# Integer softmax: ScalarE makes the two quotients and the clipped sum, VectorE rounds, GpSimd keeps only tiny passes

## The chip, the cores and the metric

The kernel is one program on one core of a Trainium2 chip. The time is that of the whole program in microseconds (us), the median of several executions. A profile of one more execution gives the durations that are used below. The engines are TensorE (PE), VectorE (DVE), ScalarE (ACT) and GpSimd (POOL).

## The reference, cut to what matters

The model is a tower of four layers on 4 pictures of 256 tokens with 192 features. The change touches one stage of nine, the attention with integers (12 heads, 16 features each). Its softmax works on integer scores, one row of 256 per token and head:

```python
def _int_softmax(x_int, sf, output_bit=8, n=15):
    x_int = x_int - jnp.max(x_int, axis=-1, keepdims=True)
    x_int = x_int + _floor_ste(x_int / 2.0) - _floor_ste(x_int / 16.0)
    x0 = jax.lax.stop_gradient(jnp.floor(-1.0 / sf))
    x_int = jnp.maximum(x_int, n * x0)
    q = _floor_ste(x_int / x0)
    r = x_int - x0 * q
    exp_int = jnp.clip(_floor_ste((r / 2.0 - x0) * jnp.exp2(n - q)), 0.0, None)
    esum = jnp.minimum(jnp.sum(exp_int, axis=-1, keepdims=True), 2.0 ** 31 - 1.0)
    factor = _floor_ste((2.0 ** 31 - 1.0) / esum)
    exp_int = _floor_ste(exp_int * factor / 2.0 ** (31 - output_bit + 1))
    return (exp_int, 1.0 / 2.0 ** (output_bit - 1))
```

The probabilities are then multiplied with the values of their head.

## The kernel before, in words

The stages run one after the other. Inside `integer_softmax_attention` the 48 pairs of picture and head are worked in 24 groups of two. A group is four blocks of 128 rows by 256 scores, so one VectorE pass over a group is 128x1024. Each engine has its own program, a loop over the groups g that is written out by hand; an engine runs its instructions in the order written, and counters (semaphores) hold it where it needs another's result. Nothing is scheduled by a planner.

For one group the steps are these. TensorE makes the scores S in PSUM (two buffers, by g % 2). VectorE takes the row maxima (`maxima`, L2710). ScalarE subtracts them and writes integers DI (`differences`, L2652). VectorE shifts DI right by one and by four (`shifts`, L2717 and L2718), and GpSimd adds the first and subtracts the second (L2695, L2698) into XN. VectorE clips XN and makes the integer quotient Q and a power of two POW (`quotient`, L2723 to L2729). Then it makes the exponentials in X with two passes that have two tensor inputs (L2733, L2734), rounds them down with two more (L2735, L2736), sums them (L2737) and turns the four sums in each partition into factors with five tiny instructions (L2738 to L2744); all that is `exponentials`. ScalarE multiplies X by the factor (`scale`, L2659), VectorE rounds that to the probabilities PR (`probabilities`, L2751). TensorE transposes PR into T, ScalarE copies T to PT (`copy_out`, L2667), TensorE multiplies PT with the values into O, and ScalarE reads O out after every second group (`read_out`, L2673).

On VectorE the helper `then` makes an instruction signal a counter and makes the engine wait for it before the next one starts. In its loop VectorE has three groups in hand: the maxima and shifts of g, the quotient and exponentials of g - 1, the probabilities of g - 2.

Of the kernel before, what the change touches and what calls it, by code (L numbers as in the profile page):

```python
# [15 lines left out]
I32 = mybir.dt.int32  # L16
# [2549 lines left out]
def integer_softmax_attention(nc, c, Q8, V, OT, x0_neg2, x0_inv, x0_15, x0_neg):  # L2566
# [4 lines left out]


# [5 lines left out]
    with ExitStack() as ctx:  # L2578
# [3 lines left out]
        DI = sbuf(nc, ctx, "DI", [P, 2, ROWS, SEQ], I32)  # L2582
        HALVED = sbuf(nc, ctx, "HALVED", [P, ROWS, SEQ], I32)
        SIXTEENTH = sbuf(nc, ctx, "SIXTEENTH", [P, ROWS, SEQ], I32)
        XN = sbuf(nc, ctx, "XN", [P, 2, ROWS, SEQ], I32)
# [5 lines left out]
        total = sbuf(nc, ctx, "total", [P, ROWS])  # L2591
        factor = sbuf(nc, ctx, "factor", [P, 2, ROWS])
        round_up = sbuf(nc, ctx, "round_up", [P, 1])
        s = ctx.enter_context(stage_semaphores(
            nc, "bias_made scores_in max_done diff_done shifted x_half x_done clipped step factor_done scaled "
            "probs_done turned copied out_in out_read"))
# [3 lines left out]
        def _(pe):  # L2600
            def scores(g):
                if g >= 2:
                    pe.wait_ge(s["diff_done"], ROWS * (g - 1))
# [30 lines left out]

            for g in range(n + 3):
                if g < n:
                    scores(g)
                for i in (2 * (g - 2), 2 * (g - 2) + 1):
                    if 0 <= i < n_pairs:
                        turn(i)  # L2640
                    if 1 <= i <= n_pairs:
                        values(i - 1)

        @block.scalar
        def _(act):
            def differences(g):
                act.wait_ge(s["max_done"], g + 1)
                if g >= 2:
                    act.wait_ge(s["shifted"], 2 * (g - 1))
                    act.wait_ge(s["x_half"], g - 1)  # L2650
                for r in range(ROWS):
                    nc.scalar.activation(DI[:, g % 2, r, :], S[g % 2][:, r, :], ACT.Identity,  # L2652
                                         bias=neg_max[:, g % 2, r:r + 1]).then_inc(s["diff_done"], 1)

            def scale(g):
                act.wait_ge(s["bias_made"], 1)
# [18 lines left out]

            for g in range(n + 2):
                if g < n:
                    differences(g)
# [9 lines left out]
        @block.gpsimd  # L2688
        def _(pool):
            pool.memset(round_up[:, :], -0.5 + 2.0 ** -18).then_inc(s["bias_made"], 1)  # L2690
            for g in range(n):
                pool.wait_ge(s["shifted"], 2 * (g + 1))
                if g >= 2:
                    pool.wait_ge(s["clipped"], g - 1)
                nc.gpsimd.tensor_tensor(XN[:, g % 2, :, :], DI[:, g % 2, :, :], HALVED[:, :, :], ALU.add  # L2695
                                        ).then_inc(s["x_half"], 1)
                pool.wait_ge(s["x_half"], g + 1)
                nc.gpsimd.tensor_tensor(XN[:, g % 2, :, :], XN[:, g % 2, :, :], SIXTEENTH[:, :, :], ALU.subtract  # L2698
                                        ).then_inc(s["x_done"], 1)

        @block.vector
        def _(dve):
# [10 lines left out]
            def shifts(g):  # L2713
                dve.wait_ge(s["diff_done"], ROWS * (g + 1))
                if g >= 1:
                    dve.wait_ge(s["x_done"], g)
                ts(HALVED[:, :, :], DI[:, g % 2, :, :], 1, None, ALU.arith_shift_right).then_inc(s["shifted"], 1)  # L2717
                ts(SIXTEENTH[:, :, :], DI[:, g % 2, :, :], 4, None, ALU.arith_shift_right  # L2718
                   ).then_inc(s["shifted"], 1)
# [12 lines left out]
            def exponentials(g, x):  # L2732
# [5 lines left out]
                then(ts(total[:, :], total[:, :], 2.0 ** 31, None, ALU.min))  # L2738
                then(nc.vector.reciprocal(total[:, :], total[:, :]))
                then(ts(total[:, :], total[:, :], 2.0 ** 31, -0.5 + 2.0 ** -18, ALU.mult, ALU.add))  # L2740
                then(ts(total[:, :], total[:, :], ROUND, ROUND, ALU.add, ALU.subtract))
# [200 lines left out]
```

## Time and profile before

| | |
|---|---|
| median of 3 runs | 5287.28 us (5283.96 to 5310.97) |
| the profiled execution's own time | 5290.4 us |
| its span in the profile | 5288.7 us |
| VectorE busy over the span | 3769.7 us (71%) |
| ScalarE busy over the span | 2547.1 us (48%) |
| GpSimd busy over the span | 2680.8 us (51%) |

The shares over the whole span mix nine stages with different limits. The stage that is changed takes only 4131.7 to 4557.9 us of the span, and is read by itself. In a row of the timeline the first number is the start of an instruction in us from the span's start and the second its duration; "x4" merges four instructions in a row; the brackets at the end give how long the engine had been idle before it and what released it.

### The profile page before, as it was taken

To read this page: it belongs to the slowest core of one execution; us is meant where nothing else is said; L and a number is where in the kernel's file an instruction comes from. 1 tells how busy PE (TensorE), PEld (TensorE's weight loads), DVE (VectorE), ACT (ScalarE), POOL (GpSimd) and SP (SyncE) were. 2 spreads that over 40 slices of the span, in tenths; PEclk is the share of its full clock that TensorE was granted. 3 is DMA by queue.
4 is the path that set the end of the run, shared out by engine and by line. 5 is a ranking of instruction groups with operands and counts; after the bars stand their busy time and mean duration, and the time that the engine had idled before them with its cause. 6 is when DMAs were issued, how large, how long until landed. Compare 5 with 4: busy or idle time off the path is not lost. (4 is left out here: it accounts for less than half of the span.)

```text
span 5288.7 us, 39649 instructions
## 1 busy us (share of the span) xinstructions
PE 4110.3 (78%) x12103; PEld 2003.5 (38%) x12103; DVE 3769.7 (71%) x2899; ACT 2547.1 (48%) x4461; POOL 2680.8 (51%) x1264
## 2 busy tenths in 40 slices
PE   2598988989888989898989879696986111499795
PEld 1133333333333333333333334392545000279452
DVE  0299999999999999999999964403313899622263
ACT  0466676767676767666766653332011222212242
POOL 4178788888888888888787850111000233111000
PEclk9899999999999999999999988897575555599896
DMA  1223232323232232223232310070010000139100
GB/s 43 88 78 142 73 135 80 133 77 115 105 108 102 101 119 94 116 85 135 82 128 85 135 48 1 22 230 26 0 54 10 0 0 0 27 100 254 33 1 9
DMA packets 94975, 419.46 MB, mean 79 GB/s; under 512 B 18811, under 2 KB 39732, under 8 KB 58508
## 3 DMA queue, kind: packets, MB, share of 16 engines
q1 hardware_dynamic: 86292, 402.00, 22.2%
q0 software_dynamic: 5792, 8.30, 0.5%
q10 hardware_dynamic: 2680, 6.62, 0.5%
q8 instruction: 99, 1.62, 0.1%
q14 instruction: 112, 0.92, 0.1%
HBM read 400.87 MB, written 16.01 MB: 79 GB/s over the span
## 5 line engine op out<-in xcount | busy, mean ns | idle before, releaser
L832 POOL TENSOR_TENSOR H<-H,CR 128x2048 f32<-128x2048 f32 x352 | 1591.6, 4529 | 352.7 <-DVE H L892 352.4
L892 DVE TENSOR_TENSOR_SCAN H<-DA,DB 128x2048 f32<-128x2048 f32 x384 | 1696.8, 4419 | 83.0 <-PE Y L715 74.9
L715 PE MATMUL Y<-H,ident 128*128 128x512 f32 x3072 | 1457.0, 626 | 99.8 <-POOL H L832 99.8
L767 ACT ACTIVATE DA<-DT,A 128x512 f32<-128x512 f32 x1536 | 974.6, 710 | 148.4 <-DVE H L892 147.2
L715 PEld LDWEIGHTS Y<-H,ident 128*128 128x128 f32 x3072 | 609.3, 202 | 945.4 <-issue 785.6
L879 DVE TENSOR_TENSOR DB<-DTUP,BR 128x2048 f32<-128x2048 f32 x384 | 882.2, 2297 | 83.6 <-ACT DTUP L775 62.3
L419 PE MATMUL R<-FO,WIN 96*128 96x512 f32 x792 | 371.4, 605 | 37.8 <-ACT G L467 32.8
L436 PE MATMUL R<-U,DG 128*128 128x508 f32 (+3 forms) x792 | 356.6, 593 | 7.9 <-ACT U L427 7.9
L2618 PE MATMUL T<-ident_b,PR 128*128 128x128 bf16 x192 | 29.0, 307 | 355.4 <-DVE PR L2751 355.4
L419 PEld LDWEIGHTS R<-FO,WIN 96*128 96x128 f32 x792 | 149.6, 192 | 244.0 <-issue 176.9
L436 PEld LDWEIGHTS R<-U,DG 128*128 128x128 f32 x792 | 148.2, 190 | 205.9 <-issue 174.7
L2690 POOL MEMSET round_up<- 128x1 f32 x1 | 0.1, 98 | 431.6 <-POOLq L52 431.6
L2695 POOL TENSOR_TENSOR XN<-DI,HALVED 128x1024 int32<-128x1024 int32 x24 | 78.5, 3270 | 246.6 <-DVE SIXTEENTH L2718 246.6
L1485 PE MATMUL R<-XF,WU 96*128 96x128 f32 x1656 | 198.2, 280 | 4.0 <-DMA WU<-s_up 1.7
L343 POOL TENSOR_TENSOR DTU<-DTU,G 128x512 f32<-128x512 f32 x97 | 123.0, 1268 | 148.0 <-DVE DTU L336 148.0
L1485 PEld LDWEIGHTS R<-XF,WU 96*128 96x128 f32 x1656 | 195.4, 196 | 6.4 <-issue 3.4
L2659 ACT ACTIVATE X<-X,round_up,factor 128x256 f32<-128x256 f32 x96 | 49.7, 588 | 293.1 <-DVE factor L2744 293.1
L381 PE MATMUL R<-FO,ones 96*96 96x512 f32 x132 | 102.8, 923 | 106.6 <-ACT FO L376 106.6
L775 ACT COPY DTUP<-DTU 128x512 f32<-128x512 f32 x96 | 56.1, 585 | 264.1 <-DVE DB L879 264.1
L1310 POOL IOTA counts<- 128x64 int32 x2 | 0.4, 212 | 337.7 <-POOLq L52 337.7
L360 PE MATMUL R<-DTU,WL 128*96 128x512 f32 x132 | 78.1, 721 | 106.7 <-POOL DTU L343 106.7
L2618 PEld LDWEIGHTS T<-ident_b,PR 128*128 128x128 bf16 x192 | 16.6, 131 | 376.3 <-DVE PR L2751 366.9
(495 smaller groups left out, 6271.5 us busy)
## 6 DMA issues: line engine op xcount, KB each, us to landing
BR<-bc_rows SPq DMA_DIRECT2D x130, 1024.0 KB, 6.9
CR<-bc_rows SPq DMA_DIRECT2D x130, 1024.0 KB, 6.4
WU<-s_up SPq DMA_DIRECT2D x25, 1152.0 KB, 8.4
WD<-s_down SPq DMA_DIRECT2D x25, 576.0 KB, 5.0
WD<-a_w SPq DMA_DIRECT2D x23, 579.0 KB, 3.9
WU<-a_w SPq DMA_DIRECT2D x23, 576.0 KB, 5.0
DG<-m_diag SPq DMA_DIRECT2D x17, 768.0 KB, 4.4
WIN<-m_in SPq DMA_DIRECT2D x17, 576.8 KB, 4.7
```

The lines of the kernel that those rows point to most:

```text
L343: nc.gpsimd.tensor_tensor(DTU[:, m, half[h]], DTU[:, m, half[h]], G[:, m, half[h]], ALU.mult).then_inc(s["gated"], 1)
L360: nc.tensor.matmul(R[o][0:KP, :], wout[:, IT - 1, o * KP:(o + 1) * KP], DTU[:, IT - 1, half[g]], start=False, stop=True).then_inc(s["out_i ...
L381: ins = nc.tensor.matmul(R[0][0:KP, :], c["ones"][0:KP, 0:KP], HT[:, k, :], start=(k == 0), stop=(k == KC - 1))
L419: ins = nc.tensor.matmul(R[bank][:, :], win[:, k, m * P:(m + 1) * P], HT[:, k, :], start=(k == 0), stop=(k == KC - 1))
L436: ins = nc.tensor.matmul(r3[:, :, back:], DG[:, (TAPS - 1 - back) * IT + m, :], x3[:, :, 0:SEQ - back], start=(back == 0), stop=(back == T ...
L715: ins = nc.tensor.matmul(Y[:, :], c["ident"][:, :], H[:, v % RING, r, :], start=(n == 0), stop=(n == STATE - 1))
L767: nc.scalar.activation(DA[:, v % RING, r, :], DT[:, m, half[j % 2]], ACT.Exp, scale=A[:, t % 2, at:at + 1]).then_inc(s["da_ready"], 1)
L832: nc.gpsimd.tensor_tensor(H[:, v % RING, :, :], H[:, v % RING, :, :], CR[:, q, :, :], ALU.mult).then_inc(s["hc_done"], 1)
L879: nc.vector.tensor_tensor(DB[:, :, :], DTUP[:, :].rearrange("p (a t) -> p a t", a=1).to_broadcast([P, QROWS, HALF]), BR[:, q, :, :], ALU.m ...
L892: nc.vector.tensor_tensor_scan(H[:, v % RING, :, :].rearrange("p r t -> p (r t)"), DA[:, v % RING, :, :].rearrange("p r t -> p (r t)"), DB ...
L1485: ins = nc.tensor.matmul(R[i % NR][:, a * SLOT:(a + 1) * SLOT], WU[:, n % NW, k, column:column + P], XF[:, j % 2, k, :], start=(k == 0), s ...
L2695: nc.gpsimd.tensor_tensor(XN[:, g % 2, :, :], DI[:, g % 2, :, :], HALVED[:, :, :], ALU.add).then_inc(s["x_half"], 1)
```

## The change

ScalarE no longer writes an integer difference. From the scores it makes two fractional numbers, XA = 1.5 * d - 0.25 and XB = d / 16 - 15 / 32, where d is the score less its maximum; the products of the maximum with 1.5 and with 1/16 come from GpSimd as `offset_a` and `offset_b`, four numbers in each of the 128 partitions. Adding and subtracting 1.5 * 2^23 (ROUND) on VectorE rounds to a whole number: one pass does it to XB, and one pass with two tensor inputs does it to XA and subtracts XB. So the two integer shifts on VectorE and the two integer passes on GpSimd are gone. The last rounding step of the exponentials, the clip at zero and the sum are now one ScalarE instruction for each block (Relu with a sum as second output). The loops are ordered anew.

```diff
-                nc.gpsimd.tensor_tensor(XN[:, g % 2, :, :], DI[:, g % 2, :, :], HALVED[:, :, :], ALU.add
-                                        ).then_inc(s["x_half"], 1)
-                pool.wait_ge(s["x_half"], g + 1)
-                nc.gpsimd.tensor_tensor(XN[:, g % 2, :, :], XN[:, g % 2, :, :], SIXTEENTH[:, :, :], ALU.subtract
-                                        ).then_inc(s["x_done"], 1)
+                pool.wait_ge(s["max_done"], g + 1)
                 if g >= 2:
-                    pool.wait_ge(s["clipped"], g - 1)
+                    pool.wait_ge(s["parts_done"], 2 * ROWS * (g - 1))
+                nc.gpsimd.tensor_scalar(offset_a[:, g % 2, :], neg_max[:, g % 2, :], 1.5, -0.25, ALU.mult, ALU.add
+                                        ).then_inc(s["offsets_done"], 1)
+                nc.gpsimd.tensor_scalar(offset_b[:, g % 2, :], neg_max[:, g % 2, :], 1.0 / 16, -15.0 / 32, ALU.mult,
+                                        ALU.add).then_inc(s["offsets_done"], 1)
...
+            def parts(g):
+                act.wait_ge(s["offsets_done"], 2 * (g + 1))
                 if g >= 2:
-                    act.wait_ge(s["shifted"], 2 * (g - 1))
-                    act.wait_ge(s["x_half"], g - 1)
+                    act.wait_ge(s["x_done"], g - 1)
                 for r in range(ROWS):
-                    nc.scalar.activation(DI[:, g % 2, r, :], S[g % 2][:, r, :], ACT.Identity,
-                                         bias=neg_max[:, g % 2, r:r + 1]).then_inc(s["diff_done"], 1)
+                    nc.scalar.activation(XA[:, g % 2, r, :], S[g % 2][:, r, :], ACT.Identity, scale=1.5,
+                                         bias=offset_a[:, g % 2, r:r + 1]).then_inc(s["parts_done"], 1)
+                    nc.scalar.activation(XB[:, g % 2, r, :], S[g % 2][:, r, :], ACT.Identity, scale=1.0 / 16,
+                                         bias=offset_b[:, g % 2, r:r + 1]).then_inc(s["parts_done"], 1)
+
+            def exponentials(g):
+                act.wait_ge(s["constants_made"], 2)
+                act.wait_ge(s["whole_done"], g + 1)
+                if g >= 2:
+                    act.wait_ge(s["factor_done"], g - 1)
+                for r in range(ROWS):
+                    nc.scalar.activation(X[:, g % 2, r, :], X[:, g % 2, r, :], ACT.Relu, bias=less_whole[:, 0:1],
+                                         accum_out=total[:, g % 2, r:r + 1]).then_inc(s["exp_done"], 1)
...
+            parts(0)
             for g in range(n + 2):
-                if g < n:
-                    differences(g)
+                if 1 <= g <= n:
+                    exponentials(g - 1)
+                if g + 1 < n:
+                    parts(g + 1)
...
             def quotient(g, x):
+                dve.wait_ge(s["parts_done"], 2 * ROWS * (g + 1))
+                then(ts(XB[:, g % 2, :, :], XB[:, g % 2, :, :], ROUND, None, ALU.add))
+                if g >= 2:
+                    dve.wait_ge(s["probs_done"], g - 1)
+                stt(out=x, in0=XA[:, g % 2, :, :], scalar=ROUND, in1=XB[:, g % 2, :, :], op0=ALU.add,
+                    op1=ALU.subtract).then_inc(s["x_done"], 1)
                 dve.wait_ge(s["x_done"], g + 1)
-                ts(x, XN[:, g % 2, :, :], x0_15[:, 0:1], None, ALU.max).then_inc(s["clipped"], 1)
-                dve.wait_ge(s["clipped"], g + 1)
-
+                then(ts(x, x, x0_15[:, 0:1], None, ALU.max))
...
-                then(ts(x, x, -0.25, WHOLE, ALU.add, ALU.add))
-                then(ts(x, x, WHOLE, 0.0, ALU.subtract, ALU.max))
-                then(nc.vector.tensor_reduce(total[:, :], x, AX.X, ALU.add))
...
+                ts(x, x, -0.25, WHOLE, ALU.add, ALU.add).then_inc(s["whole_done"], 1)
+
+            def factors(g):
+                dve.wait_ge(s["exp_done"], ROWS * (g + 1))
...
-            for g in range(n + 2):
-                x = X[:, (g - 1) % 2, :, :]
+            maxima(0)
+            for g in range(n + 1):
+                if g + 1 < n:
+                    maxima(g + 1)
                 if g < n:
-                    maxima(g)
-                if g >= 2:
-                    probabilities(g - 2)
-                if 1 <= g <= n:
-                    quotient(g - 1, x)
+                    quotient(g, X[:, g % 2, :, :])
+                if g >= 1:
+                    factors(g - 1)
                 if g < n:
-                    shifts(g)
-                if 1 <= g <= n:
-                    exponentials(g - 1, x)
+                    powers(g, X[:, g % 2, :, :])
+                if g >= 1:
+                    probabilities(g - 1)
```

The instructions on VectorE, in the middle of the loop, before the change: from the clip of one group to the first rounding of its exponentials.

```order
L2723 TENSOR_SCALAR X<-XN,x_15_25023 128x1024
L2726 TENSOR_SCALAR Q<-X,x_inv 128x1024
L2727 TENSOR_SCALAR Q<-Q 128x1024
L2729 TENSOR_SCALAR POW<-Q 128x1024
L2717 TENSOR_SCALAR HALVED<-DI 128x1024
L2718 TENSOR_SCALAR SIXTEENTH<-DI 128x1024
L2733 SCALAR_TENSOR_TENSOR X<-Q,x_neg,X 128x1024
L2734 SCALAR_TENSOR_TENSOR X<-X,x_neg_25025,POW 128x1024
L2735 TENSOR_SCALAR X<-X 128x1024
L2736 TENSOR_SCALAR X<-X 128x1024
L2737 TENSOR_REDUCE total<-X 128x4
```

The same engine after the change, from the last of the five tiny instructions of group g - 1 (`factors`) through `powers` of group g, PR of g - 1 and the maxima of g + 2 to the power of two of group g + 1.

```order
L2754 TENSOR_SCALAR factor<-total 128x4
L2741 SCALAR_TENSOR_TENSOR X<-Q,x_neg,X 128x1024
L2742 SCALAR_TENSOR_TENSOR X<-X,x_neg_25025,POW 128x1024
L2743 TENSOR_SCALAR X<-X 128x1024
L2760 TENSOR_SCALAR PR<-X 128x1024
L2722 TENSOR_REDUCE neg_max<-S_25251 128x4
L2727 TENSOR_SCALAR XB<-XB 128x1024
L2730 SCALAR_TENSOR_TENSOR X<-XA,XB 128x1024
L2733 TENSOR_SCALAR X<-X,x_15_25023 128x1024
L2734 TENSOR_SCALAR Q<-X,x_inv 128x1024
L2735 TENSOR_SCALAR Q<-Q 128x1024
L2737 TENSOR_SCALAR POW<-Q 128x1024
```

The two shifts, the second rounding and the sum have left; the rounding of XB and the combination of XA with XB have come. The tiny instructions, which ran just after the sum of their own group, now run a group later, between POW and `powers`, and PR stands behind `powers` instead of behind the maxima.

ScalarE, in a group with a read-out, before: the scaling, the differences of the group after it, and the copies.

```order
L2659 ACTIVATE X<-X,round_up,factor 128x256 x4
L2652 ACTIVATE DI<-S_25250,neg_max 128x256 x4
L2667 COPY PT<-T_25252 128x512
L2673 COPY QKV<-O_25255 128x256
L2667 COPY PT<-T_25253 128x512
```

The same engine after the change, from the last XA and XB of a group (of four pairs) to the first of the next.

```order
L2651 ACTIVATE XA<-S_25251,offset_a 128x256
L2653 ACTIVATE XB<-S_25251,offset_b 128x256
L2676 COPY PT<-T_25252 128x512
L2682 COPY QKV<-O_25254 128x256
L2676 COPY PT<-T_25253 128x512
L2668 ACTIVATE X<-X,round_up,factor 128x256 x4
L2662 ACTIVATE X,total<-X,less_whole 128x256 x4
L2651 ACTIVATE XA<-S_25250,offset_a 128x256
L2653 ACTIVATE XB<-S_25250,offset_b 128x256
```

ScalarE now has 16 instead of 8 activations for a group. The scaling of a group stands behind the parts XA and XB of the group two on, and behind the copies; before, it stood ahead of the differences.

## Rows read from the trace of the kernel before

**Rows 1.** Busy time of each engine in the changed stage alone
```profile
4131.70:4557.90 426.20, 66.05 (x384) 25.88 (x384) 378.73 (x432) 116.26 (x252) 154.55 (x49) 0.50 0.00 0
```

**Rows 2.** Timeline of VectorE over one group in the middle
```profile
4312.32 1.22 DVE L2710 TENSOR_REDUCE neg_max<-S 128x4 f32<-128x1024 f32 x1
4314.49 0.69 DVE L2751 TENSOR_SCALAR PR<-X 128x1024 bf16<-128x1024 f32 x1 [0.94 <-ACT X L2659]
4315.09 0.75 DVE L2723 TENSOR_SCALAR X<-XN,x 128x1024 f32<-128x1024 int32 x1
4315.88 0.75 DVE L2726 TENSOR_SCALAR Q<-X,x_inv 128x1024 f32<-128x1024 f32 x1
4316.66 0.69 DVE L2727 TENSOR_SCALAR Q<-Q 128x1024 f32<-128x1024 f32 x1
4317.39 0.69 DVE L2729 TENSOR_SCALAR POW<-Q 128x1024 int32<-128x1024 f32 x1
4318.12 0.69 DVE L2717 TENSOR_SCALAR HALVED<-DI 128x1024 int32<-128x1024 int32 x1
4318.73 0.69 DVE L2718 TENSOR_SCALAR SIXTEENTH<-DI 128x1024 int32<-128x1024 int32 x1
4319.33 1.28 DVE L2733 SCALAR_TENSOR_TENSOR X<-Q,x_neg,X 128x1024 f32<-128x1024 f32 x1
4320.65 3.24 DVE L2734 SCALAR_TENSOR_TENSOR X<-X,x_neg,POW 128x1024 f32<-128x1024 f32 x1
4323.92 2.71 DVE L2735 TENSOR_SCALAR X<-X 128x1024 f32<-128x1024 f32 x1
4326.67 0.69 DVE L2736 TENSOR_SCALAR X<-X 128x1024 f32<-128x1024 f32 x1
4327.40 1.22 DVE L2737 TENSOR_REDUCE total<-X 128x4 f32<-128x1024 f32 x1
4328.65 0.17 DVE L2738 TENSOR_SCALAR total<-total 128x4 f32<-128x4 f32 x1
...
4329.69 1.22 DVE L2710 TENSOR_REDUCE neg_max<-S 128x4 f32<-128x1024 f32 x1
```

**Rows 3.** Timeline of GpSimd over the same group
```profile
4319.50 3.31 POOL L2695 TENSOR_TENSOR XN<-DI,HALVED 128x1024 int32<-128x1024 int32 x1 [10.78 <-DVE SIXTEENTH L2718]
4322.89 3.20 POOL L2698 TENSOR_TENSOR XN<-XN,SIXTEENTH 128x1024 int32<-128x1024 int32 x1
```

**Rows 4.** All instructions of two lines: duration in ns min/median/max, first and last start
```profile
L2734 DVE SCALAR_TENSOR_TENSOR X<-X,x_neg,POW x24: 1285/3244/3245, 4147.0 to 4545.5; 128x1024 f32<-128x1024 f32 x24
L2695 POOL TENSOR_TENSOR XN<-DI,HALVED x24: 2338/3310/3312, 4136.6 to 4528.2; 128x1024 int32<-128x1024 int32 x24
```

**Rows 5.** Timeline of ScalarE over the same group
```profile
4312.38 2.07 ACT L2659 ACTIVATE X<-X,round_up,factor 128x256 f32<-128x256 f32 x4 [12.20 <-DVE factor L2744]
4314.36 1.54 ACT L2652 ACTIVATE DI<-S,neg_max 128x256 int32<-128x256 f32 x4
4315.88 0.59 ACT L2667 COPY PT<-T 128x512 bf16<-128x512 bf16 x1
```

**Rows 6.** Timeline of ScalarE in another stage: activations with a sum
```profile
3240.77 0.47 ACT L1167 ACTIVATE PR<-S,neg_max 128x256 f32<-128x256 f32 x1 [3.44 <-DVE neg_max L1178]
3241.14 0.19 ACT L1167 ACTIVATION_READ_ACCUMULATOR PR<-S,neg_max 128x1 f32 x1
3241.23 0.47 ACT L1167 ACTIVATE PR<-S,neg_max 128x256 f32<-128x256 f32 x1
```

**Rows 7.** GpSimd's nearest row to the two offsets, from another stage
```profile
L577 POOL TENSOR_SCALAR A<-A x17: 371/372/402, 171.1 to 2967.2; 128x48 f32<-128x48 f32 x17
```

**Rows 8.** Timeline: the stage's first maxima, last probabilities, and the next stage's first VectorE instruction
```profile
4132.40 1.22 DVE L2710 TENSOR_REDUCE neg_max<-S 128x4 f32<-128x1024 f32 x1 [1.73 <-PE S L2608]
...
4552.80 0.69 DVE L2751 TENSOR_SCALAR PR<-X 128x1024 bf16<-128x1024 f32 x1 [2.26 <-ACT X L2659]
...
4557.95 0.15 DVE L2516 TENSOR_SCALAR k_c<-s_q 128x1 f32<-128x1 f32 x1 [4.45 <-PEq L52]
```

More of the change, by code:

```diff
@@ L2581, in integer_softmax_attention @@
         O = [psum(nc, ctx, f"O{i}", [P, HALF]) for i in range(2)]
[L2582 to L2585, printed above, removed]
+        XA = sbuf(nc, ctx, "XA", [P, 2, ROWS, SEQ])
+        XB = sbuf(nc, ctx, "XB", [P, 2, ROWS, SEQ])
         X = sbuf(nc, ctx, "X", [P, 2, ROWS, SEQ])
@@ L2590, in integer_softmax_attention @@
         neg_max = sbuf(nc, ctx, "neg_max", [P, 2, ROWS])
-        total = sbuf(nc, ctx, "total", [P, ROWS])
+        offset_a = sbuf(nc, ctx, "offset_a", [P, 2, ROWS])
+        offset_b = sbuf(nc, ctx, "offset_b", [P, 2, ROWS])
+        total = sbuf(nc, ctx, "total", [P, 2, ROWS])
         factor = sbuf(nc, ctx, "factor", [P, 2, ROWS])
         round_up = sbuf(nc, ctx, "round_up", [P, 1])
+        less_whole = sbuf(nc, ctx, "less_whole", [P, 1])
         s = ctx.enter_context(stage_semaphores(
-            nc, "bias_made scores_in max_done diff_done shifted x_half x_done clipped step factor_done scaled "
-            "probs_done turned copied out_in out_read"))
+            nc, "constants_made scores_in max_done offsets_done parts_done x_done step whole_done exp_done factor_done "
+            "scaled probs_done turned copied out_in out_read"))
         block = ctx.enter_context(nc.Block())
@@ L2602, in scores @@
                 if g >= 2:
-                    pe.wait_ge(s["diff_done"], ROWS * (g - 1))
+                    pe.wait_ge(s["parts_done"], 2 * ROWS * (g - 1))
                 for r in range(ROWS):
@@ L2633, in values @@
                 ins.then_inc(s["out_in"], 1)
+            scores(0)
             for g in range(n + 3):
-                if g < n:
-                    scores(g)
+                if g + 1 < n:
+                    scores(g + 1)
                 for i in (2 * (g - 2), 2 * (g - 2) + 1):
@@ L2674, in read_out @@
                                    ).then_inc(s["out_read"], 1)
+            parts(0)
             for g in range(n + 2):
-                if g < n:
-                    differences(g)
+                if 1 <= g <= n:
+                    exponentials(g - 1)
+                if g + 1 < n:
+                    parts(g + 1)
                 if g >= 2:
@@ L2708, in maxima @@
                 if g >= 2:
-                    dve.wait_ge(s["diff_done"], ROWS * (g - 1))
+                    dve.wait_ge(s["offsets_done"], 2 * (g - 1))
                 nc.vector.tensor_reduce(neg_max[:, g % 2, :], S[g % 2][:, :, :], AX.X, ALU.max, negate=True
                                         ).then_inc(s["max_done"], 1)
[L2713 to L2719, printed above, removed]
-            def quotient(g, x):
+            def quotient(g, x):
+                dve.wait_ge(s["parts_done"], 2 * ROWS * (g + 1))
[4 more added lines that the diff above has]
+                    op1=ALU.subtract).then_inc(s["x_done"], 1)
                 dve.wait_ge(s["x_done"], g + 1)
-                ts(x, XN[:, g % 2, :, :], x0_15[:, 0:1], None, ALU.max).then_inc(s["clipped"], 1)
-                dve.wait_ge(s["clipped"], g + 1)
+                then(ts(x, x, x0_15[:, 0:1], None, ALU.max))
                 then(ts(Q[:, :, :], x, x0_inv[:, 0:1], -0.5, ALU.mult, ALU.add))
@@ L2730, in quotient, with powers @@
                         float((127 + EXP_STEPS - 1) * 2 ** 23), ALU.mult, ALU.add))
-            def exponentials(g, x):
+            def powers(g, x):
                 then(stt(out=x, in0=Q[:, :, :], scalar=x0_neg[:, 0:1], in1=x, op0=ALU.mult, op1=ALU.add))
                 then(stt(out=x, in0=x, scalar=x0_neg2[:, 0:1], in1=POW[:, :, :], op0=ALU.add, op1=ALU.mult))
-                then(ts(x, x, -0.25, WHOLE, ALU.add, ALU.add))
-                then(ts(x, x, WHOLE, 0.0, ALU.subtract, ALU.max))
-                then(nc.vector.tensor_reduce(total[:, :], x, AX.X, ALU.add))
[L2738 to L2741, printed above, removed]
+                ts(x, x, -0.25, WHOLE, ALU.add, ALU.add).then_inc(s["whole_done"], 1)
+            def factors(g):
+                dve.wait_ge(s["exp_done"], ROWS * (g + 1))
+                sums = total[:, g % 2, :]
+                then(ts(sums, sums, 2.0 ** 31, None, ALU.min))
+                then(nc.vector.reciprocal(sums, sums))
+                then(ts(sums, sums, 2.0 ** 31, -0.5 + 2.0 ** -18, ALU.mult, ALU.add))
+                then(ts(sums, sums, ROUND, ROUND, ALU.add, ALU.subtract))
                 if g >= 2:
                     dve.wait_ge(s["scaled"], ROWS * (g - 1))
-                ts(factor[:, g % 2, :], total[:, :], 2.0 ** -24, None, ALU.mult).then_inc(s["factor_done"], 1)
-                dve.wait_ge(s["factor_done"], g + 1)
+                ts(factor[:, g % 2, :], sums, 2.0 ** -24, None, ALU.mult).then_inc(s["factor_done"], 1)
             def probabilities(g):
```

8 lines of the change are left out of this document (3 added, 5 removed).

## Prediction, made before the changed kernel was run

> **What bounds the kernel now.** First the busy times of the changed stage alone [rows 1]: of 426.2 us VectorE is busy 378.7, GpSimd 154.6, ScalarE 116.3, TensorE 66.1. The reader sees one engine at 89% and no other near it. Then VectorE's timeline over one group [rows 2]: from one maxima to the next it is 17.37 us (4312.32 to 4329.69), and 24 groups of that make nearly the whole stage. Within a group the starts stand back to back, except at three places. After the maxima VectorE stands 0.95 us for ScalarE's scaling. And two instructions are far longer than their like: the second pass with two tensor inputs takes 3.24 us and the one before it, of the same shape, 1.28; the rounding behind it takes 2.71 us and the next rounding 0.69. Then GpSimd's timeline [rows 3]: exactly there its two integer passes run. Then all executions of both lines [rows 4]: L2734 takes 1285 ns at least, and 3244 at the median; GpSimd's add takes 2338 ns at least, and 3310 at the median. So the two engines shut each other out: GpSimd's add, started at 4319.50, waits for the end of VectorE's pass at 4320.61 and then works; VectorE's next pass, started 4320.65, waits for it; and so on once more. Nothing else waits for GpSimd here.
>
> The Trainium skill's page "SBUF — State Buffer", section "SBUF: two separate sides", says the same: the pair of ports that VectorE and GpSimd share is locked by whichever starts first, for the whole instruction, and a VectorE instruction counts when it uses both its ports or has two SBUF inputs. The trace agrees, by 1.96 us lost at L2734 [rows 2, 4]. By this rule the two small GpSimd passes that are left would still lock VectorE out, each for its own length.
>
> **What the change takes out of a group**, from start to start in [rows 2]:
> - the two shifts: 4318.12 to 4319.33, 1.21 us;
> - the second rounding 0.73 and the sum 1.25 (they become ScalarE's Relu);
> - the lock: L2734 takes 3.27 instead of 1.32 (what L2733 takes), L2735 2.75 instead of 0.73: 1.95 + 2.02 = 3.97 us;
> - the wait for the scaling, 0.95 us, if ScalarE is in time (below);
> - a little of two hand-overs: an instruction of 0.69 us is followed after 0.60 where the next one doesn't wait for it, after 0.73 where it does (PR and Q in these rows). The last rounding is now followed by PR, and the maxima by the rounding of XB: about 0.13 + 0.09.
>
> Together 8.33 us.
>
> **What it adds to VectorE**: the rounding of XB, a pass like Q's second (0.73), and the combination of XA and XB, one like L2733 (1.32): 2.05 us. The clip now reads floats; Q's first pass, which does, takes the same 0.75. So a group costs 17.37 - 8.33 + 2.05 = 11.1 us before any lock. The lock: GpSimd makes both offsets just after the maxima, when VectorE rounds XB and combines. No row has so small a pass (128x4) on GpSimd. From below, it slips in between and costs nothing; from above, each takes the 0.37 us of the nearest row, 128x48 [rows 7], and VectorE stands all that time: 0.74. I take 0.4, the middle, since 4 columns should take less than 48. **A group is then 11.5 us**, 11.1 to 11.85 by these bounds.
>
> **Does ScalarE keep up?** It gets 4 Relu and 4 more activations a group, and stands idle 12.2 us of each group now [rows 5]. It is busy per group: Relu with sum, 0.46 from start to start [rows 6], four of them 1.84 + 0.2; eight parts at twice "four in 1.54" [rows 5], 3.1; two copies 1.2; scaling 2.07; every second group a read-out, at most a copy's 0.6. That is 8.7 us of 11.5. But its order matters more than its sum. Count from the end of the last rounding of group g - 1, which frees the Relu. Relu ends at 2.1. VectorE meanwhile does PR (starts at once) and the maxima (0.5 to 1.7); it then rounds XB to 2.4; the first offset slips in behind that, and the second at the latest behind the combination, so both are there between 2.9 and 4.3. The parts of group g + 1 run from there, at the latest to 7.4; the copies to 8.6, with a read-out 9.2. The factor of g - 1 comes when POW is done, at 1.6 + 5.1 + 1.03 + 0.4 for the lock, 8.2. Scaling takes 2.1 us (from its start at 4312.38 to PR's at 4314.49 [rows 2, 5]), so ends at 10.7, or 11.3 with a read-out. VectorE wants it at 11.4, behind `powers`. So the scaling is hidden by `powers` (1.32 + 1.32 + 0.6 = 3.2 us), with 0.1 to 0.7 to spare at the unfavourable end; if that cover were gone it would cost its whole 2.1 us. Relu is hidden by PR, maxima and `quotient` (6.5 us). Behind ScalarE's waiting Relu stand the parts of g + 1, which VectorE wants only a whole group later.
>
> TensorE and its clock stay out of it: 66 us busy, granted clock 0.50 throughout, the level 1.2 GHz [rows 1].
>
> **Ends of the stage** [rows 8]. From the first maxima (4132.40) to the next stage's first instruction (4557.95) it is 425.55 us. After: maxima 1.22, offsets 0.5, parts 3.1, then VectorE's first group without factors and PR, 0.73 + 1.32 + 0.79 + 0.78 + 0.73 + 0.73 + 1.32 + 1.32 + 0.69 = 8.4: 13.2 to the first "rounded". Then 23 groups of 11.5, less one PR that the first lacks (0.6): 263.9. Then Relu 2.1, factors 1.04 beside the copies, which hold the scaling until about 3.7, scaling 2.1: 5.9; from PR on as now, 4552.80 to 4557.95, 5.15. Sum 288.2, so 137.4 less.
>
> **The sum.** The profiled execution took 5290.4 us; 5290.4 - 137.4 = 5153. The median of the runs shown lies 3.1 lower, so I forecast **5150**. Each us in a group is worth 23 us: 11.1 gives 5141, 11.85 gives 5158.
>
> **Rivals.**
> - **ScalarE sets the pace.** Take every bound against it: second offset at 4.5 (two passes of 0.37), eight parts with no overlap, at the whole 0.47 of an activation of this shape [rows 6], to 8.3; copies to 9.5, read-out 10.1, scaling 2.1 and hand-overs 0.2 to 12.3 in every second group, 11.8 in the others. A group averages 12.1, so 23 x 0.6 = 14 us later: **5164**. For it: the parts go from four instructions to eight behind a late offset. Against: activations overlap in every row shown. The Trainium skill's page "ScalarE: Activation LUTs", section "Rules for kernel authors", speaks against this change: max, add and multiply belong on VectorE. The trace agrees on the price (four activations 2.07 us, a VectorE pass 0.69 [rows 2, 5]), but here the dear engine idles.
> - **GpSimd is shut out** (the other side). If its offsets never get the ports while VectorE goes from instruction to instruction, they come when VectorE first stands still, at PR, 10.5 us into the group. Then offsets 0.74, parts 3.1, copies 1.2, scaling 2.1, hand-overs 0.6 and PR 0.6 come one after another: 18.8 us a group. 13.2 + 23 x 18.8 - 0.6 + 11.05 = 456, 30 more than now: **5318**, slower. The change loses when a group passes 17.5 us, that is when the offsets land later than about 10 us after the maxima begin. Against: GpSimd's long passes waited for one VectorE instruction only, 0.97 us [rows 3, 4].
> - **Half of that**: the offsets, or the sums, come some us late, and a group lands at 16.3 to 18.6: no change that can be told.
>
> **Chances.** VectorE sets the pace with 11.1 to 11.9 us: 0.75. ScalarE sets it, 11.9 to 13: 0.17. Shut out: 0.04. The last: 0.04. Both first cases are faster by over 2%, so faster 0.92, same 0.04, slower 0.04; 0.5% (26 us) is about what this measurement tells from no change, its three runs lying 27 us apart. The range reaches from 11.1 us a group, less the 3.3 us by which the fastest run shown lies below the median, to 12.6 us: **5137 to 5176**. All of it is on the side of faster.
>
> **What would show it.** Right: from maxima to maxima 11.1 to 11.9 us; L2742 at 1.28 us and L2743 at 0.69; no wait of VectorE ahead of PR, or below 0.3; ScalarE waiting for the factor in most groups; GpSimd's offsets at or below 0.4 us, the instructions behind them longer by no more. Wrong: PR waits for the scaling by 1 us and more (ScalarE sets the pace), or the offsets start several us after the maxima (shut out), or a VectorE pass is stretched well past its like.

## The result, and the profile after

The changed kernel takes 5134.07 us, the median of 4 runs (5122.44 to 5146.44), against 5285.62 us of the kernel before (4 runs, 5273.56 to 5310.97). The ratio is 0.9708, with a 95% interval of 0.9663 to 0.9752. A second timing on another chip job gave 0.9711 (0.9689 to 0.9732). The forecast was 5150 and the range 5137 to 5176: direction and mechanism came as forecast, the gain was larger, and the time lies 3 us below the range's lower end.

The profiled execution took 5141.17 us, 149.2 less than that of before (5290.4). The changed stage alone, from its first maxima to the next stage's first VectorE instruction, went from 425.55 us [rows 8] to 272.70 us, 152.85 less. The other eight stages together came out 3.6 us longer in this execution; over all profiled executions of this case they took between 4844 and 4876 us. All experiments below are therefore read in the stage, which repeats to 0.02 us where a kernel was profiled twice (272.70 and 272.72, 255.24 and 255.26).

Busy time of each engine in the changed stage, the row that answers to [rows 1] (stretch, PE, PEld, DVE, ACT, POOL, granted clock, DMA):

```profile
4136.70:4409.40 272.70, 66.61 (x380) 25.85 (x376) 251.87 (x384) 197.46 (x540) 39.25 (x48) 0.50 0.00 0
```

VectorE is still the busy one, 252 of 273 us (92%), ScalarE has gone from 116 to 197, and GpSimd's 39 us for 48 tiny passes is a number to look into. VectorE's timeline over one group, which answers to [rows 2]; the lines left out are Q's two passes and four of the five tiny instructions:

```profile
4258.84 1.22 DVE L2722 TENSOR_REDUCE neg_max<-S 128x4 f32<-128x1024 f32 x1
4259.97 0.68 DVE L2727 TENSOR_SCALAR XB<-XB 128x1024 f32<-128x1024 f32 x1
4260.69 1.22 DVE L2730 SCALAR_TENSOR_TENSOR X<-XA,XB 128x1024 f32<-128x1024 f32 x1
4261.95 0.75 DVE L2733 TENSOR_SCALAR X<-X,x 128x1024 f32<-128x1024 f32 x1
...
4264.26 0.69 DVE L2737 TENSOR_SCALAR POW<-Q 128x1024 int32<-128x1024 f32 x1
...
4265.81 0.17 DVE L2754 TENSOR_SCALAR factor<-total 128x4 f32<-128x4 f32 x1
4265.89 1.28 DVE L2741 SCALAR_TENSOR_TENSOR X<-Q,x_neg,X 128x1024 f32<-128x1024 f32 x1
4267.20 1.28 DVE L2742 SCALAR_TENSOR_TENSOR X<-X,x_neg,POW 128x1024 f32<-128x1024 f32 x1
4268.52 0.69 DVE L2743 TENSOR_SCALAR X<-X 128x1024 f32<-128x1024 f32 x1
4269.12 0.68 DVE L2760 TENSOR_SCALAR PR<-X 128x1024 bf16<-128x1024 f32 x1
4269.73 1.22 DVE L2722 TENSOR_REDUCE neg_max<-S 128x4 f32<-128x1024 f32 x1
```

From maxima to maxima it is 10.89 us instead of 17.37. No instruction is longer than its like, no bracket with a wait is left, and PR follows the last rounding at once. GpSimd's and ScalarE's timelines over the same group, which answer to [rows 3] and [rows 5]:

```profile
4260.14 0.57 POOL L2708 TENSOR_SCALAR offset_a<-neg_max 128x4 f32<-128x4 f32 x1 [9.06 <-DVE neg_max L2722]
4260.79 1.18 POOL L2710 TENSOR_SCALAR offset_b<-neg_max 128x4 f32<-128x4 f32 x1
```

```profile
4258.40 0.51 ACT L2662 ACTIVATE X<-X,less_whole 128x256 f32<-128x256 f32 x1 [1.08 <-issue]
...
4262.00 0.47 ACT L2651 ACTIVATE XA<-S,offset_a 128x256 f32<-128x256 f32 x1 [1.52 <-POOL offset_b L2710]
...
4264.86 1.12 ACT L2676 COPY PT<-T 128x512 bf16<-128x512 bf16 x2
4266.01 2.08 ACT L2668 ACTIVATE X<-X,round_up,factor 128x256 f32<-128x256 f32 x4
```

It is GpSimd that now waits for VectorE. The first offset was started at 4260.14 and ended at 4260.71, 0.06 us after VectorE's rounding of XB; the second started at 4260.79 and ended at 4261.97, 0.06 us after the combination (4261.91). VectorE's next instructions start 0.04 us after the one before, as they do wherever one waits for the other. ScalarE's scaling ends at 4268.09, 1.03 us before VectorE wants it. All executions of two lines (ns, min/median/max), which answer to [rows 4]: L2742 is what L2734 was.

```profile
L2742 DVE SCALAR_TENSOR_TENSOR X<-X,x_neg,POW x24: 1284/1285/1286, 4148.0 to 4397.0; 128x1024 f32<-128x1024 f32 x24
L2710 POOL TENSOR_SCALAR offset_b<-neg_max x24: 192/1182/1183, 4138.4 to 4380.8; 128x4 f32<-128x4 f32 x24
```

The second offset takes 0.19 us in the first two groups, where VectorE makes maxima or stands, and 1.18 in the loop. The stage's waits, in us, times and longest:

```profile
POOL offset_a L2708 <- DVE neg_max L2722: 204.6, 24, 11.5
...
ACT XA L2651 <- POOL offset_b L2710: 35.9, 23, 3.1
...
ACT X L2668 <- DVE factor L2754: 4.4, 2, 3.4
...
DVE PR L2760 <- ACT X L2668: 2.2, 1, 2.2
```

VectorE's wait ahead of PR, 25.5 us in 24 groups before, is one wait of 2.2 us, in the last group. The ends of the stage in VectorE's timeline, which answer to [rows 8], with the first and the last "rounded" of the working:

```profile
4136.79 2.36 DVE L2722 TENSOR_REDUCE neg_max<-S 128x4 f32<-128x1024 f32 x2 [1.74 <-PE S L2607]
...
4149.33 0.69 DVE L2743 TENSOR_SCALAR X<-X 128x1024 f32<-128x1024 f32 x1
...
4398.27 0.69 DVE L2743 TENSOR_SCALAR X<-X 128x1024 f32<-128x1024 f32 x1
...
4404.35 0.69 DVE L2760 TENSOR_SCALAR PR<-X 128x1024 bf16<-128x1024 f32 x1 [2.20 <-ACT X L2668]
4409.49 0.15 DVE L2516 TENSOR_SCALAR k_c<-s_q 128x1 f32<-128x1 f32 x1 [4.45 <-PEq L52]
```

### The profile page after: what moved, and what is told of

Its sections match the earlier page's. It is cut to its first block and busy times, and to the rows that moved or that the text cites. A ratio compares the mean times of both kernels' runs of the same rounds, so it can differ in the third digit from the quotient of the medians.

```text
span 5139.4 us, 39912 instructions
## 1 busy us (share of the span) xinstructions
PE 4109.8 (80%) x12103; PEld 2001.3 (39%) x12103; DVE 3642.3 (71%) x2851; ACT 2627.6 (51%) x4749; POOL 2565.3 (50%) x1265
## 5 line engine op out<-in xcount | busy, mean ns | idle before, releaser
L1167 ACT ACTIVATE PR<-S,neg_max 128x256 f32<-128x256 f32 x192 | 89.1, 469 | 138.5 <-DVE neg_max L1178 138.5
L1682 DVE TENSOR_SCALAR YS<-D,XG 128x192 f32<-128x192 f32 x46 | 19.2, 418 | 185.8 <-PE D L1505 185.8
L555 POOL TENSOR_TENSOR E<-E,E 128x512 f32<-128x512 f32 x99 | 125.4, 1267 | 49.7 <-ACT E L547 49.7
L1178 DVE TENSOR_REDUCE neg_max<-S 128x2 f32<-128x512 f32 x96 | 66.2, 691 | 89.8 <-PE S L1118 89.8
```

The source lines that it names most:

```text
L555: nc.gpsimd.tensor_tensor(E3[:, :], E3[:, :], E1[:, m, :], ALU.add).then_inc(s["lost_done"], 1)
L1167: nc.scalar.activation(PR[:, i % NP, q, :], S[i % 3][:, q, :], ACT.Exp, bias=neg_max[:, i, q:q + 1], accum_out=total[:, i, q:q + 1]).then_ ...
```

## Experiments

The theory after the result: VectorE sets the pace, ScalarE is well ahead of it, and a tiny GpSimd pass costs VectorE nothing, because it gets the ports at the hand-over from one VectorE instruction to the next (theory 1). Its rival is the prediction's term: each GpSimd pass holds VectorE out for its own length. The stage's length (first maxima to the next stage's first VectorE instruction) and the usual distance from maxima to maxima, out of each trace:

| kernel | a group, us | stage, us |
|---|---|---|
| before | 17.37 | 425.55 |
| changed | 10.89 | 272.70 and 272.72 |
| offsets on ScalarE | 10.89 | 272.69 |
| one more GpSimd pass, one input | 10.89 to 11.55 by width | 275.52 |
| one more GpSimd pass, two inputs | 10.89 to 12.85 by width | 282.50 |
| more ScalarE work | 10.89 to 12.41 by number | 280.34 |
| sum back on VectorE | 12.95 | 322.19 |
| before, integer passes on VectorE | 15.90 | 390.59 |
| probabilities ahead of `powers` | 13.13 and 13.28 in turns | 326.10 |
| whole XB | 10.16 | 255.24 and 255.26 |
| whole XB and whole exponentials | 9.82 and 10.09 in turns | 248.12 |
| the same, offsets on ScalarE | 9.44 | 237.50 |

### Offsets on ScalarE

```diff
             def parts(g):
...
+                act.wait_ge(s["max_done"], g + 1)
...
+                nc.scalar.activation(offset_a[:, g % 2, :], neg_max[:, g % 2, :], ACT.Identity, scale=1.5,
+                                     bias=quarter[:, 0:1]).then_inc(s["offsets_done"], 1)
+                nc.scalar.activation(offset_b[:, g % 2, :], neg_max[:, g % 2, :], ACT.Identity, scale=1.0 / 16,
+                                     bias=fifteen[:, 0:1]).then_inc(s["offsets_done"], 1)
...
-            for g in range(n):
...
-                nc.gpsimd.tensor_scalar(offset_a[:, g % 2, :], neg_max[:, g % 2, :], 1.5, -0.25, ALU.mult, ALU.add
-                                        ).then_inc(s["offsets_done"], 1)
-                nc.gpsimd.tensor_scalar(offset_b[:, g % 2, :], neg_max[:, g % 2, :], 1.0 / 16, -15.0 / 32, ALU.mult,
-                                        ALU.add).then_inc(s["offsets_done"], 1)
```

> The two offsets (128x4) are made on ScalarE, GpSimd has no pass in the loop. Theory 1 (a tiny GpSimd pass slips between two VectorE instructions and costs VectorE nothing): a group stays at 10.9 us, VectorE's passes keep their lengths, the whole time stays within 0.5% of the changed kernel; ScalarE starts the parts 1 to 1.5 us earlier in the group. Theory 2 (the prediction's: each pass holds VectorE out for its own length, 0.2 us, hidden in some row that was read as normal): a group falls by up to 0.4 us, to 10.5, and the time by up to 9 us.

A group is 10.89 us and the stage 272.69, to 0.01 us that of the changed kernel (5137.39 us, one run). ScalarE's timeline has the offsets right behind Relu, and the first part starts 2.05 us after the maxima begin (4233.44 to 4235.49) instead of 3.16 (4258.84 to 4262.00):

```profile
4234.99 0.28 ACT L2653 ACTIVATE offset_a<-neg_max,quarter 128x4 f32<-128x4 f32 x1
4235.18 0.28 ACT L2655 ACTIVATE offset_b<-neg_max,fifteen 128x4 f32<-128x4 f32 x1
```

So GpSimd's two passes cost VectorE nothing, and the 1.5 us for which ScalarE waited for them were hidden. The prediction's lock term, 0.4 us a group, is refuted.

### One more GpSimd pass, of growing width

```diff
+                if 3 <= g < 21:
+                    w = (16, 48, 128, 256, 512, 1024)[(g - 3) // 3]
...
+                    nc.gpsimd.tensor_scalar(PADO[:, 0:w], PAD[:, 0:w], 1.5, -0.25, ALU.mult, ALU.add
+                                            ).then_inc(s["pad_done"], 1)
```

With one input:

> Behind the two offsets GpSimd makes one more pass with one input and no use, 16, 48, 128, 256, 512 and 1024 columns wide, each width in three groups (3 to 20). Theory 1 (GpSimd waits for the end of the running VectorE instruction, and VectorE's next one is late only by what the pass is longer than the hand-over): nothing to see at 16 and 48, at most 0.1 us at 128, then growing with the width to about 1 us at 1024. Theory 2 (VectorE stands for the whole pass, its start included): 0.2 us at 16, 0.3 to 0.4 at 48, 1.2 or more at 1024. Theory 3 (only passes with two inputs lock VectorE out): no VectorE instruction longer at any width.

With two inputs (an addition of PAD and PAD2, `nc.gpsimd.tensor_tensor`, in the same place):

> The same with a pass of two inputs (an addition). Theory 1: nothing at 16 and 48 columns, then growing to about 2 us at 1024, what the two integer passes of the kernel before cost each (1.95 and 2.02). Theory 2: 0.2 us at 16, 2.3 at 1024 (the length of such a pass alone). Theory 3 gives the same as theory 1 here, and differs by one input giving nothing.

The pass is started while VectorE clips (0.75 us), so Q's first pass, 0.75 us by itself, is what comes behind it. In the timelines of VectorE and GpSimd, the narrowest pass with one input, then the widest with one and with two:

```profile
4142.27 0.72 POOL L2720 TENSOR_SCALAR PADO<-PAD 128x16 f32<-128x16 f32 x1
4142.96 0.75 DVE L2744 TENSOR_SCALAR Q<-X,x_inv 128x1024 f32<-128x1024 f32 x1
```

```profile
4318.04 0.75 DVE L2743 TENSOR_SCALAR X<-X,x 128x1024 f32<-128x1024 f32 x1
...
4318.13 1.57 POOL L2720 TENSOR_SCALAR PADO<-PAD 128x1024 f32<-128x1024 f32 x1
4318.82 1.42 DVE L2744 TENSOR_SCALAR Q<-X,x_inv 128x1024 f32<-128x1024 f32 x1
```

```profile
4329.78 0.75 DVE L2743 TENSOR_SCALAR X<-X,x 128x1024 f32<-128x1024 f32 x1
...
4329.87 2.86 POOL L2720 TENSOR_TENSOR PADO<-PAD,PAD 128x1024 f32<-128x1024 f32 x1
4330.56 2.71 DVE L2744 TENSOR_SCALAR Q<-X,x_inv 128x1024 f32<-128x1024 f32 x1
```

From such rows, for each width (the three groups agree to 0.01 us): how long after the end of the clip the GpSimd pass ended, and how much longer than 0.75 us Q's pass was.

| columns | one input: past the clip, us | Q longer by, us | two inputs: past the clip, us | Q longer by, us |
|---|---|---|---|---|
| 16 | 0.07 | 0 | 0.08 | 0 |
| 48 | 0.09 | 0 | 0.15 | 0 |
| 128 | 0.17 | 0 | 0.32 | 0.07 |
| 256 | 0.28 | 0.03 | 0.59 | 0.34 |
| 512 | 0.48 | 0.24 | 1.13 | 0.89 |
| 1024 | 0.91 | 0.67 | 2.20 | 1.96 |

Every pair that is not nil differs by 0.24 to 0.25 us. As the ends tell it, GpSimd gets in when VectorE's instruction ends, and VectorE's next one is late by what GpSimd's pass lasts beyond 0.24 us from there. Four columns end 0.06 us past VectorE's instruction, far inside that. Theory 1 holds, though one input at 1024 costs 0.67 us and not the about 1 that it forecast; and the two inputs at 1024 give about the 1.95 and 2.02 us that the kernel before lost at its two integer passes. Its rows bear the sum out for two other VectorE instructions: GpSimd's passes end 2.20 us past L2733 and past L2734 [rows 2, 3], and L2734 is 1.96 us longer than its like, L2735 2.02, so 0.24 and 0.18 us were free. Theory 3 falls: one input locks as well. Theory 2 had the widest pass with two inputs at 2.3 us and the narrow ones at 0.2 to 0.4; it falls by the narrow ones.

### More ScalarE work

```diff
+                if 5 <= g < 21:
+                    extra = (1, 2, 4, 6)
...
+                    for k in range(extra[(g - 5) // 4]):
+                        nc.scalar.activation(PADO[:, k, :], PAD[:, :], ACT.Identity, bias=round_up[:, 0:1]
+                                             ).then_inc(s["pad_done"], 1)
                 if 1 <= g <= n:
                     scale(g - 1)
```

> ScalarE gets useless activations of 128x256 ahead of each scaling: 1 in turns 5 to 8, 2 in 9 to 12, 4 in 13 to 16, 6 in 17 to 20, each some 0.4 us. If VectorE alone sets the pace and ScalarE is ahead by the 0.9 to 1.0 us that the profile shows between the scaling's end and the probabilities' start: groups stay at 10.9 us with 1 and 2, become 11.4 to 11.7 with 4 and 12.2 to 12.5 with 6, and the wait stands ahead of the probabilities. If ScalarE were the pace already, each activation would cost 0.4 us from the first on: 11.3, 11.7, 12.5, 13.3.

Groups with one and two more activations stay at 10.89 us. With four they are 11.34 and 11.61 in turns (the longer has a read-out), with six 12.12 and 12.41. The new wait stands where it was expected, in the later part of the loop:

```profile
DVE PR L2770 <- ACT X L2670: 6.9, 8, 1.4
```

So ScalarE is ahead by about 1 us of a group of 10.9, and can take two more passes of 128x256 for nothing, not four (three were not tried).

### The sum back on VectorE

```diff
-                if 1 <= g <= n:
-                    exponentials(g - 1)
...
-                ts(x, x, -0.25, WHOLE, ALU.add, ALU.add).then_inc(s["whole_done"], 1)
+                then(ts(x, x, -0.25, WHOLE, ALU.add, ALU.add))
+                then(ts(x, x, WHOLE, 0.0, ALU.subtract, ALU.max))
+                nc.vector.tensor_reduce(total[:, g % 2, :], x, AX.X, ALU.add).then_inc(s["exp_done"], ROWS)
```

> One part undone: the clip at zero and the sum go back to VectorE (two passes, behind the last rounding), ScalarE makes only the parts, copies and scaling. If a VectorE-bound loop pays start to start what the rows of before show: 0.73 + 1.25 us, a group of 12.8 to 12.9 us, some 45 us more than the changed kernel. If ScalarE's Relu had a price of its own in the changed kernel: less than 1.5 us more a group.

A group is 12.95 us, 2.06 more, and the stage 49.5 us longer. VectorE's timeline has the three passes back to back; the sum starts 0.81 us after the clip, not 0.73, which is the part that was not expected:

```profile
4205.12 0.69 DVE L2742 TENSOR_SCALAR X<-X 128x1024 f32<-128x1024 f32 x1
4205.84 0.69 DVE L2743 TENSOR_SCALAR X<-X 128x1024 f32<-128x1024 f32 x1
4206.65 1.22 DVE L2744 TENSOR_REDUCE total<-X 128x4 f32<-128x1024 f32 x1
```

### The kernel before, integer passes on VectorE

```diff
+                dve.wait_ge(s["shifted"], 2 * (g + 1))
+                nc.vector.tensor_tensor(XN[:, g % 2, :, :], DI[:, g % 2, :, :], HALVED[:, :, :], ALU.add
+                                        ).then_inc(s["x_half"], 1)
+                dve.wait_ge(s["x_half"], g + 1)
+                nc.vector.tensor_tensor(XN[:, g % 2, :, :], XN[:, g % 2, :, :], SIXTEENTH[:, :, :], ALU.subtract
+                                        ).then_inc(s["x_done"], 1)
```

These lines stand behind the shifts; GpSimd's loop with its two passes is taken out.

> The kernel before with its two integer passes moved from GpSimd to VectorE, nothing else changed. If the port lock cost the kernel before 3.97 us a group: two passes of two inputs cost VectorE 2.5 to 2.6, the stretched instructions return to 1.28 and 0.69, a group is 15.9 to 16.0 us and the time falls by 32 to 36 us. If the stretch had another cause: a group of 19.9 us, some 60 us more.

A group is 15.90 us and the stage 390.59, 34.96 less than before, though VectorE got two more passes. The two passes that were stretched are as long as their like again:

```profile
4302.67 1.27 DVE L2730 SCALAR_TENSOR_TENSOR X<-Q,x_neg,X 128x1024 f32<-128x1024 f32 x1
4303.98 1.29 DVE L2731 SCALAR_TENSOR_TENSOR X<-X,x_neg,POW 128x1024 f32<-128x1024 f32 x1
4305.30 0.69 DVE L2732 TENSOR_SCALAR X<-X 128x1024 f32<-128x1024 f32 x1
```

So the lock cost the kernel before 4.0 us a group, against the 3.97 read from its rows: 17.37 - 15.90 is 1.47, and the two passes with the wait behind the shifts take 2.5. (The whole program took 5256.35 us, one run, against 5270.31 in the same job: 14 us less and not the 32 to 36 forecast. Two single runs can't tell this, as the other stages scatter by more than the difference.)

### Probabilities ahead of `powers`

```diff
                 if g >= 1:
                     factors(g - 1)
+                    probabilities(g - 1)
                 if g < n:
                     powers(g, X[:, g % 2, :, :])
-                if g >= 1:
-                    probabilities(g - 1)
```

> The changed kernel with one order undone: the probabilities of group g - 1 stand right behind its factors, ahead of the passes that hid the scaling. If the order is worth what the prediction says: VectorE waits the scaling's 2.1 to 2.2 us in each group, 13.0 to 13.1 us a group, some 50 us more. If another wait shrinks in its place (Relu, the parts): less than 1.5 us a group.

The groups are 13.13 and 13.28 us in turns, the stage 53.4 us longer, and VectorE's waits in the stage show the whole scaling in each group:

```profile
DVE PR L2760 <- ACT X L2668: 48.5, 22, 2.3
```

The order alone, with no pass taken out, is worth 2.3 us a group, more than the 0.95 us that the kernel before lost at that place: there the maxima stood in between.

### A faster version

Two roundings on VectorE can be done by a conversion to integers. First XB alone:

```diff
-        XB = sbuf(nc, ctx, "XB", [P, 2, ROWS, SEQ])
+        XB = sbuf(nc, ctx, "XB", [P, 2, ROWS, SEQ], I32)
...
-                then(ts(XB[:, g % 2, :, :], XB[:, g % 2, :, :], ROUND, None, ALU.add))
...
-                then(ts(x, x, x0_15[:, 0:1], None, ALU.max))
+                then(ts(x, x, ROUND, x0_15[:, 0:1], ALU.subtract, ALU.max))
```

> ScalarE writes XB as 32-bit integers, so that the conversion rounds; VectorE's pass that rounded XB is gone, and ROUND is taken off in the clip. VectorE-bound: a group falls by 0.72 us to 10.2, the time by 17 us against the changed kernel. If ScalarE or the offsets stand in the way: less than 0.4 us.

Then timed:

> Whole XB alone, timed: 17 us less than the changed kernel, 168 us less than the kernel before.

A group is 10.16 us in both, the stage 17.46 us shorter than the changed kernel's. VectorE's timeline has the combination and, with two operations in one pass, a clip that is no longer than before:

```profile
4239.89 1.22 DVE L2729 SCALAR_TENSOR_TENSOR X<-XA,XB 128x1024 f32<-128x1024 f32 x1
...
4241.15 0.75 DVE L2732 TENSOR_SCALAR X<-X,x 128x1024 f32<-128x1024 f32 x1
```

Then the exponentials too, with a shift of 2^-16 in the scalar in place of the 0.25 (`x0_low` is `x0_neg2` less 2^-16); Relu reads E, without its bias, and takes 0.40 us from start to start instead of 0.49:

```diff
-                then(stt(out=x, in0=x, scalar=x0_neg2[:, 0:1], in1=POW[:, :, :], op0=ALU.add, op1=ALU.mult))
-                ts(x, x, -0.25, WHOLE, ALU.add, ALU.add).then_inc(s["whole_done"], 1)
+                if g >= 2:
+                    dve.wait_ge(s["exp_done"], ROWS * (g - 1))
+                stt(out=E[:, g % 2, :, :], in0=x, scalar=x0_low[:, 0:1], in1=POW[:, :, :], op0=ALU.add, op1=ALU.mult
+                    ).then_inc(s["whole_done"], 1)
```

> As the run with whole XB, and the second pass of the exponentials also writes integers, so that VectorE's last rounding pass is gone (0.73 us). VectorE alone would need 9.4 us a group. From the run with whole XB: ScalarE's scaling ends 9.7 us after the last rounding (4238.24 to 4247.93), about 10.1 in groups with a read-out. If ScalarE's row of work sets the pace now: 9.8 and 10.1 in turns, 10.0 on the mean, 4 us less than with whole XB alone, and VectorE waits 0.3 to 0.7 us ahead of the probabilities. If VectorE still sets it: 9.4, 17 us less.

VectorE now waits for ScalarE, as the first theory there said: groups of 9.82 and 10.09 us in turns, and a wait ahead of PR in each. But it need not be the amount of ScalarE's work: ScalarE stands 2.28 us a group for the second offset, which ends only behind VectorE's clip. Lines of VectorE, GpSimd and ScalarE:

```profile
4231.34 0.69 DVE L2763 TENSOR_SCALAR PR<-X 128x1024 bf16<-128x1024 f32 x1 [0.28 <-ACT X L2670]
...
4234.33 0.75 DVE L2734 TENSOR_SCALAR X<-X,x 128x1024 f32<-128x1024 f32 x1
4234.43 0.71 POOL L2712 TENSOR_SCALAR offset_b<-neg_max 128x4 f32<-128x4 f32 x1
4235.17 0.47 ACT L2653 ACTIVATE XA<-S,offset_a 128x256 f32<-128x256 f32 x1 [2.28 <-POOL offset_b L2712]
...
4241.43 0.69 DVE L2763 TENSOR_SCALAR PR<-X 128x1024 bf16<-128x1024 f32 x1 [0.56 <-ACT X L2670]
```

And with the offsets on ScalarE:

> The same, with the offsets made on ScalarE behind Relu. They are there when Relu and the maxima are done, not only when VectorE lets GpSimd in, so the parts start 1.2 us earlier in the group. If the late offsets are what makes ScalarE the pace in the run before: a group falls to 9.4 us, no wait ahead of the probabilities, 34 us less than the changed kernel. If ScalarE's own work is: no less than 9.8.

A group is 9.44 us, the stage 237.50. PR follows the exponentials at once, and ScalarE's scaling waits for the factor:

```profile
4229.24 1.28 DVE L2749 SCALAR_TENSOR_TENSOR E<-X,x_low,POW 128x1024 int32<-128x1024 f32 x1
4230.44 0.69 DVE L2767 TENSOR_SCALAR PR<-X 128x1024 bf16<-128x1024 f32 x1
```

```profile
4228.06 2.08 ACT L2680 ACTIVATE X<-X,round_up,factor 128x256 f32<-128x256 f32 x4 [0.36 <-DVE factor L2761]
```

So it was the late offsets that held the version before, and VectorE sets the pace again. The same edit that was worth nothing in the changed kernel is worth 10.6 us here. The four kernels were timed beside each other, 5 runs each:

> The changed kernel unchanged, beside the others: a group of 10.9 us, about 151 us less than the kernel before.

| kernel | median, us | ratio to before (95%) |
|---|---|---|
| changed kernel | 5131.88 | 0.9711 (0.9689 to 0.9732) |
| whole XB | 5110.78 | 0.9677 (0.9656 to 0.9697) |
| and whole exponentials | 5108.20 | 0.9661 (0.9645 to 0.9677) |
| and offsets on ScalarE | 5093.40 | 0.9641 (0.9625 to 0.9656) |

The last beats both kernels: 38 us under the changed one by the medians, 35.2 us by the stage, and the runs of the two don't overlap. Whole XB with and without whole exponentials can't be told apart by their times, only by the stage.

## Why the prediction was off, point by point

**The step that failed is the lock**: "VectorE stands all that time: 0.74. I take 0.4, the middle". The mechanism was right for the kernel before (integer passes on VectorE: 34.96 us less), the price of the two small passes was mis-sized: it is nothing (a group is 10.89 us with them and without), the bound that the prediction called the lower one. What the passes' own length says is not what VectorE loses; the first 0.24 us past VectorE's instruction are free (the two series of widths). The upper bound could have been lower as well: the trace of before has smaller passes on GpSimd than the 128x48 that was taken, though of another kind (conversions of 1x23 at 0.19 us, memsets of 128x2 at 0.10), and an offset alone takes 0.19. The Trainium skill's page "SBUF — State Buffer", section "SBUF: two separate sides", gives the pair to whichever starts first for the whole instruction. The runs agree for wide passes, but for 0.24 us of what they run past VectorE's instruction; with narrow ones VectorE lost nothing, and there the measurement decides. At 23 groups the term made 9.2 us of the 15.5 by which the stage came out shorter than the 288.2 forecast.

**Two hand-overs were priced too high**, 0.19 us a group, 4.4 us in all. The combination of XA and XB takes 1.26 from start to start, not the 1.32 of the pass that it was likened to, whose scalar is read from a tensor. And the last of the tiny instructions is followed after 0.08 us, since `powers` doesn't wait for it; before, the five cost 1.04 with a wait behind the last (after: 4264.98 to 4265.89, 0.91). These two, with the ends below, are also why the time fell out of the range, whose floor was a group of 11.1 us with the lock at nothing: by the forecast's own sum such a stage takes 279.0 us, and it took 272.7. That the median lies just 3 us outside is within the scatter of the other stages; the stage's 6.3 us are not.

**The ends** were 1.6 us too long: the last group has no maxima behind it (1.1), and the end from the last "rounded" to the last PR took 5.4 us, not 5.9. The fill was right: 13.2 us forecast, 4136.79 to 4150.02 measured. Together 9.2 + 4.4 + 1.6 is 15.2; hundredths in each group make the rest of the 15.5.

**Right**: the two shifts, the rounding and the sum gone, the stretched passes back at 1.28 and 0.69, no wait ahead of PR. The order's worth (2.3 us against "its whole 2.1"). That ScalarE keeps up: it had 0.9 to 1.0 us to spare instead of 0.1 to 0.7. The offsets came at 3.7 us after the last rounding, within the 2.9 to 4.3 and 0.6 us ahead of the late end that the sum went by, and the eight parts took 2.9 us instead of 3.1; together that is more than the 0.6 us by which VectorE wanted the scaling earlier. Two of the signs named for a right forecast did not come all the same: the offsets last 0.57 and 1.18 us in the loop, not 0.4 or less, and ScalarE waited for the factor in 2 groups, not in most, since the copies end about when the factor comes (both at 4265.98). **The rivals**: ScalarE's pace did not come about here, but does with 4 more activations; with whole exponentials VectorE waits for ScalarE too, there behind late offsets. The shut-out did not come about, in whole or by half: GpSimd got in at the first hand-over, each time.

Not settled is what VectorE does in the 0.24 us: the runs show that they are free, not why; and that it is the ports that are handed over is read from when the passes end, no row shows a port.

## What to carry to other kernels

When GpSimd and VectorE run side by side, wide GpSimd passes cost VectorE most of their length (at 1024 columns 0.67 us with one input, 1.96 with two) and can be dearer than doing them on VectorE itself (34.96 us gained here by taking them back); tiny ones cost it nothing here, and are late instead, by up to a VectorE instruction each. Price a hand-over by whether the next instruction waits for the last one (from start to start 0.73 us if it waits and 0.60 if not for a pass of 0.69, 0.20 and 0.08 for a tiny one), since such tenths repeat in each group and set the floor of a range. Once the engine that sets the pace is relieved, look which wait is next: moving the offsets gained nothing in the changed kernel and 10.6 us two steps later.

## What the hardware showed that was not expected

- VectorE's instruction behind a GpSimd pass is late by the time that the pass ends past VectorE's last instruction, less 0.24 us, alike for one input (0.91 and 0.67 at 1024 columns) and two (2.20 and 1.96). Behind another instruction it was 0.18 (L2735 of the kernel before).
- A GpSimd pass over 4 columns lasts 0.19 us alone and 0.57 and 1.18 us in the loop: of the 39 us of GpSimd in the stage some 30 are waiting (48 passes of 0.19 would be 9). Not every VectorE instruction holds it up: beside the maxima, which read PSUM, the first offset lasts 0.20 us (at 4138.11).
- A conversion to 32-bit integers on the way out costs neither ScalarE nor VectorE any time (XB: 0.36 us from start to start of the parts as before; the second pass of the exponentials 1.28 us as with floats).
